# Attention with a gated feed-forward: the value product's two halves are stored apart and added by GpSimd later, and the last stage loads a transposed x

## The edit

In attention, ScalarE copies all 128 rows of the value product at once, and two DMAs store the two halves in two parts of a DRAM tensor. In the last stage both parts are loaded and GpSimd adds them. Attention stores each batch's transposed, split x to DRAM, and the last stage loads it, so that its normalisation, transposes and split go; the last batch of attention no longer prepares an x for it either. The accumulators of the last stage, the x and the value product's loads each get a second buffer.

```diff
@@ SyncE
             def store_o(g, par):
-                sp.wait_ge(o_copied, 2 * g + 2)
+                sp.wait_ge(o_copied, g + 1)
                 sp.sem_inc(ticks, 1)
-                sp.dma_start(heads_out[bass.ds(g * P, P), :], o_s[:, par, :]).then_inc(o_stored[par], 16)
+                for half in range(2):
+                    to = heads_out[half, bass.ds(g * P, P), :].rearrange("(h d) t -> d h t", d=DH)
+                    sp.dma_start(to, o_s[half * DH:(half + 1) * DH, par, :, :]).then_inc(o_stored[par], 16)
@@ step, q == 0
-                    ln.load(sp, x, 0 if part == LAST else b + 1)
+                    if part != LAST:
+                        ln.load(sp, x, b + 1)
+                    sp.dma_start(xT_copy[b], xT[:, :, :, :].bitcast(F32)).then_inc(xT_stored, 16)
                 if part == LAST and q == 3:
                     sp.wait_ge(proj_filled, proj_count(LAST_G, KC))
                     sp.wait_ge(v_filled, LAST_G + 1)
+                    sp.wait_ge(xT_stored, BATCH * 16)
+                    load_xT(0)
@@ last stage
             def load_o(b):
                 for stored in o_stored:
-                    sp.wait_ge(stored, 16 * (b + 1) * PAIRS // 2)
-                sp.dma_start(o_in, rows(heads_out, b, INNER).rearrange("(n p) d -> p n d", p=P)).then_inc(o_loaded, 16)
+                    sp.wait_ge(stored, 2 * 16 * (b + 1) * PAIRS // 2)
+                for half, to in enumerate((o_in[b % 2], o_more[b % 2])):
+                    sp.dma_start(to, rows(heads_out[half], b, INNER).rearrange("(n p) d -> p n d", p=P)).then_inc(o_loaded[b % 2], 16)
+
+            def load_xT(b):
+                sp.dma_start(fx[b % 2].bitcast(F32), xT_copy[b]).then_inc(fx_loaded[b % 2], 16)
...
             def ffn(b, part):
                 if part != FIRST:
                     if part != LAST:
-                        sp.wait_ge(fT_low, b * KD)
+                        sp.wait_ge(gu_filled, b * HT)
                         sp.sem_inc(ticks, 1)
-                        ffn_ln.load(sp, x, b + 1)
+                        load_xT(b + 1)
                     store_y(b - 1)
                     load_xres(b)
                 if part != LAST:
-                    sp.wait_ge(o_split, OT * (b + 1))
+                    if part == FIRST:
+                        for stored in o_stored:
+                            sp.wait_ge(stored, 32 * BATCH * PAIRS // 2)
+                    else:
+                        sp.wait_ge(o_split, OT * b)
                     sp.sem_inc(ticks, 1)
                     load_o(b + 1)
...
             load_o(0)
+            load_xT(1)
             store_o(LAST_G - 1, 0)
             store_o(LAST_G, 1)
@@ GpSimd, last stage
             def ffn(b, part):
-                if part != LAST:
-                    ffn_ln.take_rstd(pool, b + 1)
+                for m in range(OT):
+                    if m == 0:
+                        pool.wait_ge(o_loaded[b % 2], b // 2 * 32 + 32)
+                    pool.tensor_tensor(o_in[b % 2][:, m, :], o_in[b % 2][:, m, :], o_more[b % 2][:, m, :], ALU.add).then_inc(o_whole, 1)
@@ TensorE
-                if q == 2:
+                if q == 2 and part != LAST:
                     transpose_x(part, b, g)
...
-            def ffn_x(b):
-                pe.wait_ge(ffn_ln.done, b)
-                if b == 1:
-                    pe.wait_ge(o_copied, 2 * LAST_G + 2)
-                else:
-                    pe.wait_ge(fT_low, (b - 1) * KD)
-                for k in range(KD):
-                    for n in range(TT):
-                        last = pe.transpose(XT[k][:, n * P:(n + 1) * P], xb[:, n, k * P:(k + 1) * P], ident[:, :])
-                    last.then_inc(fT_filled, 1)
-
             def gate_up(b, m, products):
+                x = fx[b % 2]
+                if m == 0:
+                    pe.wait_ge(fx_loaded[b % 2], b // 2 * 16 + 16)
...
                     elif b == 1:
+                        pe.wait_ge(o_copied, LAST_G + 1)
                     else:
-                        pe.wait_ge(y_done, 2 * b)
+                        pe.wait_ge(y_done, 2 * (b - 1))
@@ ScalarE
-            def copy_o_low(g, both=None):
+            def copy_o(g, both=None):
                 act.wait_ge(o_filled, 2 * g + 2)
-                if g > 0:
-                    act.wait_ge(o_copied, 2 * g)
+                if g >= 2:
+                    act.wait_ge(o_stored[g % 2], (g // 2) * 32)
                 if both is None:
                     both = bank("O", 0)
-                act.activation(o_low[:, :, :], both[DH:P, :, :], ACT.Copy).then_inc(o_low_copied, 1)
+                act.activation(o_s[:, g % 2, :, :], both[:, :, :], ACT.Copy).then_inc(o_copied, 1)
...
             def high_o(b, m):
-                act.wait_ge(o_loaded, b * 16 + 16)
+                act.wait_ge(o_whole, b * OT + m + 1)
...
-                if part != LAST:
-                    high_ffn_x(b + 1)
@@ VectorE
-            def sum_o(g, both=None):
-                if both is None:
-                    both = bank("O", 0)
-                if g >= 2:
-                    dve.wait_ge(o_stored[g % 2], (g // 2) * 16)
-                dve.wait_ge(o_low_copied, g + 1)
-                for h in range(2):
-                    rows = slice(h * DH, (h + 1) * DH)
-                    dve.tensor_tensor(o_s[rows, g % 2, :], both[0:DH, h, :], o_low[:, h, :], ALU.add) \
-                       .then_inc(o_copied, 1)
...
-                if part != LAST:
-                    ffn_ln.take_stats(dve, b + 1)
...
-                if part != LAST:
-                    ffn_ln.scale(dve, b + 1)
...
-                if part != LAST:
-                    low_ffn_x(b + 1)
```

More of the change, by code:

```diff
@@ L148, in there @@
     if kind == "XT":
-        return step % STEPS == 2
+        return step % STEPS == 2 and step // STEPS < BATCH - 1
     return 0 <= g <= LAST_G and (step <= LAST_G or kind in ("O", "Sc", "PT"))
@@ L170, with layer @@
 BEFORE = bank_history()
-def layer(nc, x, W_qkv, w_gate, w_up, w_down, W_out, w_copy, sh, heads_out, out):
+def layer(nc, x, W_qkv, w_gate, w_up, w_down, W_out, w_copy, xT_copy, sh, heads_out, out):
     ctx = ExitStack()
@@ L201, in layer @@
         inv = sb("inv", [P, 2, 4], F32)
-        o_low = sb("o_low", [DH, 2, SEQ], F32)
-        o_s = sb("o_s", [P, 2, SEQ], F32)
+        o_s = sb("o_s", [P, 2, 2, SEQ], F32)
         low_max = sb("low_max", [P, 3], F32)
@@ L222, in layer @@
         y_s = flat_prob[:, 0:1024].rearrange("p (n d) -> p n d", n=TT)
-        o_in = flat_gate[:, 0:2048].rearrange("p (n c) -> p n c", n=OT)
+        flat_v = v_s[:, :, :, :, :, :].rearrange("p b n h a c -> p (b n h a c)").bitcast(F32)
+        o_in = [v.rearrange("p (n c) -> p n c", n=OT)
+                for v in (flat_gate[:, 0:2048], o_s[:, :, :, :].rearrange("p b h t -> p (b h t)"))]
+        o_more = [v.rearrange("p (n c) -> p n c", n=OT)
+                  for v in (flat_T[:, HT * SEQ:HT * SEQ + 2048].bitcast(F32), flat_v[:, 0:2048])]
         h_s = [v[:, 0:HT * SEQ].rearrange("p (n c) -> p n c", n=HT) for v in (flat_T, flat_L)]
@@ L259, in layer @@
         PT_low = sem("PT_low")
-        o_low_copied = sem("o_low_copied")
         o_copied = sem("o_copied")
@@ L279, in layer @@
         xres_loaded = sem("f_xres_loaded")
[L280 to L283, removed]
+        o_loaded = [sem(f"f_o_loaded{i}") for i in range(2)]
+        xT_stored = sem("xT_stored")
+        fx_loaded = [sem(f"f_xT_loaded{i}") for i in range(2)]
         gu_filled = sem("f_gu_filled")
@@ L290, in layer @@
         o_high = sem("f_o_high")
+        o_whole = sem("f_o_whole")
         o_split = sem("f_o_low")
@@ L298, in layer @@
         ln = LayerNorm(nc, ctx, "a", sh, 1, ticks)
-        ffn_ln = LayerNorm(nc, ctx, "f", sh, 1, ticks)
         G, U = [both[:, 0, :] for both in double[0:2]], [both[:, 1, :] for both in double[0:2]]
-        Y, XT = [double[2][:, i, :] for i in range(2)], [double[3][:, i, :] for i in range(2)]
+        Y = [[double[2 + n][:, i, :] for i in range(2)] for n in range(2)]
+        fx = [xT[:, :, :, :], flat_L[:, HT * SEQ:HT * SEQ + 2 * KD * SEQ].rearrange("p (a k c) -> p a k c", a=2, k=KD)]
         def bank(kind, n):
@@ L328, in emptied @@
             if kind == "O":
-                return o_copied, (g - 2) * 2 + 2
+                return o_copied, (g - 2) + 1
             if kind == "proj":
@@ L424, in _ @@
             batches(lambda b, part: run_steps(b, part, step))
-            sp.wait_ge(xT_low, BATCH * KD)
-            ffn_ln.load(sp, x, 1)
             sp.wait_ge(L_ready, after(LAST_G, 2))
@@ L483, in step @@
                 mask_T(g, 0)
-                if q == 1:
+                if q == 1 and part != LAST:
                     ln.take_rstd(pool, b + 1)
@@ L733, in gate_up @@
                         for a, c in products:
-                            last = pe.matmul(bank, w[:, a, k, m * P:(m + 1) * P], xT[:, c, k, :],
+                            last = pe.matmul(bank, w[:, a, k, m * P:(m + 1) * P], x[:, c, k, :],
```

(48 more changed lines are left out.)

## The program it belongs to

```python
xn = _layernorm(x)
# attention: six projections of xn, per head
qu, ku, vu, qc, kc, vc = split(xn @ W_qkv.T)
term1 = where(causal_mask, 0.0, (qc * SCALE) @ vu.T)
lookahead = where(causal_mask, sigmoid((qu * SCALE) @ ku.T), 0.0)
Su = einsum('bhij,bhkj->bhik', term1, lookahead)
scores = where(causal_mask, neg, (qc * SCALE) @ kc.T - silu(Su))
out = (softmax(scores) @ vc) @ W_out.T
# feed-forward on the same xn, integer weights / 127
ffn = (silu(xn @ wg.T) * (xn @ wu.T)) @ wd.T
return x + out + ffn
```

## Baseline

| | |
|---|---|
| median of 3 runs | 1165.88 us (1164.71 to 1166.05) |
| profiled execution | 1163.48 us, span 1161.8 us |
| TensorE matmul busy | 1102.6 us (95%) |
| VectorE busy | 889.6 us (77%) |
| ScalarE busy | 771.6 us (66%) |
| GpSimd busy | 497.8 us (43%) |
| DMA | 43.88 MB, 11.1% of 16 engines' time in the main queue |
| chain that ended last | PE 86%, DVE 7%, ACT 4% |

### Its profile

How to read it: one execution, slowest core, us unless ns; L and a number is a source line. 1 busy time by engine, 2 the same in 40 slices (tenths; PEclk the granted TensorE clock), 3 DMA queues, 4 the chain that set the end, 5 groups by cost and what they waited for, 6 DMA issues and landing times.

```text
span 1161.8 us, 21529 instructions
## 1 busy us (share of the span) xinstructions
PE 1102.6 (95%) x8000; PEld 995.2 (86%) x8000; DVE 889.6 (77%) x1855; ACT 771.6 (66%) x1387; POOL 497.8 (43%) x599
## 2 busy tenths in 40 slices
PE   5899999999999999999999999999999858999998
PEld 4788888888888888888888888888888757999997
DVE  5587787778777877778777777877787778778885
ACT  5577777777777777777777777777777845344443
POOL 0254555455555555555555555555555553000000
PEclk9999999999999999999999999999999979999999
DMA  7000100000000000000000000000000301333332
GB/s 244 1 10 7 32 10 10 11 27 10 11 15 23 10 10 21 18 10 10 28 10 10 10 28 11 10 11 28 10 11 10 128 19 50 121 121 120 99 111 73
DMA packets 30042, 43.88 MB, mean 38 GB/s; under 512 B 1520, under 2 KB 19184, under 8 KB 29936
## 3 DMA queue, kind: packets, MB, share of 16 engines
q1 hardware_dynamic: 29936, 42.47, 11.1%
HBM read 29.88 MB, written 15.47 MB: 39 GB/s over the span
## 4 chain that ended last, share of the span: by engine, by line
PE 86%; DVE 7%; ACT 4%; issue 1%; DMA 0%; POOL 0%; DVEq 0%; ACTq 0%; POOLq 0%
PE X L620 23%; PE X L544 20%; PE X L743 7%; PE X L658 7%; PE X L734 7%; PE X L629 6%; PE X L588 5%; PE X L604 4%; PE X L559 4%; DVE o_s L1182 4%; ACT o_low L922 3%; PE X L574 3%; PE X L535 1%; PE X L722 1%; DVE low_max L1105 0%
## 5 line engine op out<-in xcount | busy, mean ns | idle before, releaser
L620 PE MATMUL X<-L_s,T_s 128*128 128x128 f32 (+3 forms) x1920 | 278.2, 303 | 9.4 <-issue 9.4
L472 POOL TENSOR_SCALAR prob<-prob,inv 128x512 f32<-128x512 f32 (+3 forms) x256 | 278.3, 1104 | 17.4 <-DVE inv L1158 17.4
L620 PEld LDWEIGHTS X<-L_s,T_s 128*128 128x128 f32 x1920 | 266.3, 191 | 19.7 <-issue 9.6
L544 PE MATMUL X<-xT,W 128*128 128x512 f32 x960 | 236.7, 399 | 1.5 <-DVE xT L1194 1.4
L544 PEld LDWEIGHTS X<-xT,W 128*128 128x128 f32 x960 | 178.1, 191 | 41.3 <-DVE xT L1194 1.8
L892 ACT ACTIVATE gate<-X 128x1024 f32<-128x1024 f32 (+1 forms) x96 | 84.7, 883 | 129.6 <-PE X L620 129.6
L1132 DVE SCALAR_TENSOR_TENSOR gate<-gate,X 128x1024 f32<-128x1024 f32 (+1 forms) x96 | 99.5, 1037 | 73.3 <-ACT gate L892 73.3
L900 ACT ACTIVATE prob<-prob,least 128x512 f32<-128x512 f32 (+3 forms) x256 | 141.3, 563 | 8.5 <-DVE least L1146 8.5
L462 POOL TENSOR_SCALAR_AFFINE_SELECT T_s<-T_s 128x512 fp32r<-128x512 f32 x128 | 111.2, 890 | 78.9 <-DVE T_s L1125 78.9
L1125 DVE TENSOR_TENSOR T_s<-X,T_s 128x1024 fp32r<-128x1024 f32 (+1 forms) x96 | 97.5, 1043 | 49.0 <-ACT T_s L878 48.8
L454 POOL TENSOR_SCALAR_AFFINE_SELECT tanh_l<-tanh_l 128x256 f32<-128x256 f32 (+1 forms) x96 | 46.2, 497 | 205.7 <-ACT tanh_l L870 205.7
(11 more groups left out here) (81 smaller groups left out, 1894.4 us busy)
## 6 DMA issues: line engine op xcount, KB each, us to landing
xb<-in_L_attn_x SPq DMA_DIRECT2D x16, 512.0 KB, 4.0
heads_out<-o_s SPq DMA_DIRECT2D x32, 256.0 KB, 2.1
gate<-heads_out SPq DMA_DIRECT2D x8, 1024.0 KB, 5.4
tanh_l<-in_L_attn_x SPq DMA_DIRECT2D x8, 512.0 KB, 4.7
out<-prob SPq DMA_DIRECT2D x8, 512.0 KB, 3.2
W<-w_copy SPq DMA_DIRECT2D x3, 768.0 KB, 8.1
tanh_l<-in_L_attn_W_qkv SPq DMA_DIRECT2D x2, 512.0 KB, 5.2
gate<-in_L_attn_W_qkv SPq DMA_DIRECT2D x2, 512.0 KB, 7.3
```

Source lines behind the costliest of these rows:

```text
L472: last = pool.tensor_scalar(v, v, inv[:, h, w - 1:w], None, ALU.mult)
L544: last = pe.matmul(out, sh.W[:, a, k, cols], xT[:, c, k, :], start=(n == 0), stop=(n == 3 * KD - 1))
L620: last = pe.matmul(both[:, h, at:at + (J + 1) * P], T_s[:, h, a, to:to + P], L_s[:, h, c, WIDE[J + 1]:WIDE[J + 1] + (J + 1) * P], start=(J ...
```

## Expected

The prediction took TensorE to bound both stages, attention and the last; 15.1 + 1 + 9.4 - 1.5 = 24 us off 1165.9 us gave 1142 us, range 1134 to 1150.

## On the chip

New time over old: 0.9832, so faster.

The changed kernel takes 1145.8 us (1145.29 to 1147.11) where the kernel before takes 1165.81 us: a ratio of 0.9832 with a 95% interval of 0.9815 to 0.9849, 20.0 us less by the medians. So the spans show less of the gain than the medians do.

What follows compares the result with a forecast made beforehand.

Steps and rivals of the forecast that it cites:

- All 15.1 us of the wait should go: Attention, 30 pairs: banks emptied about 1.55 us earlier, more than TensorE's 0.50 us wait, so 15.1 us saved.
- VectorE's lighter load gives 1 us in the last pair: Attention's last pair: without the sums, the look-ahead product's 9.4 us wait behind ScalarE and VectorE shrinks by 1 us.
- The transposes cost 7.3 us and a wait of 1.1, and the last batch's 1.0 more: Last stage's 56 transposes, their wait, and 8 transposes in attention's last batch all go: 9.4 us saved.
- Batch 1 is tight, 1.5 us: Last stage, batch 1: halves load only after the last pair's store, and ScalarE stands behind the sum; 1.5 us lost.
- GpSimd and the larger loads lie beside TensorE: Last stage: GpSimd's sums and loads a batch ahead run beside TensorE; queue share grows from 0.32 to about 0.5.
- The strongest way to the other side: Last stage: late loads and sums stall ScalarE; TensorE waits 3.5 us or more in seven batches, giving about 1167 us.

## Review

### Why the prediction was right, and where steps of it missed

The forecast was 1142 us, in a range of 1134 to 1150; 1145.8 us came, 20.0 us less than before instead of 24. The mechanism it named, banks released sooner for a waiting TensorE, is what the runs show. That its size for this came out near was luck, and its term for the last pair was wrong.

**The main cause.** Most of the gain comes from two PSUM banks (PSUM is the memory that TensorE writes its sums to) given back sooner in attention. Before, ScalarE copied half of the value product (1.03 us) and VectorE added twice (1.4 us) before the next scores could use the banks. TensorE stood still, and TensorE sets the time. With one ScalarE copy, a pair of heads takes 28.18 us instead of 28.68 us. The value product's part of the change alone took the kernel from 1165.07 to 1152.67 us. With two additions a pair put back on VectorE as spare work that held no bank the whole change took 1144.1 us, no longer than without them: in the pairs the work removed from VectorE was worth nothing, and the bank was worth all. The rest of the gain is the transposes that the stored x makes needless: with this part alone the kernel went from 1165.07 to 1155.99 us.

**The account in spans** (us, negative is shorter; the stretches are cut at the starts of the value products):

| stretch | forecast | measured |
|---|---|---|
| start-up, to the third pair | 0 | +0.7 |
| 29 pairs of attention, without the transposes of the last batch | -14.6 | -13.4 |
| the last batch's 8 transposes | -1.0 | -0.9 |
| last pair (with the 30th wait) and the drain behind it | -1.5 | +0.8 |
| last stage, to the last matmul | -6.9 | -6.0 |
| last sum and store | 0 | +1.2 |
| sum | -24.0 | -17.6 |

**"All 15.1 us of the wait should go": the size came out near, the step was wrong.** The forecast compared the earlier release (1.55 us; the rows of before give 403.18 less 401.67, 1.51 us) with the wait (0.50 us) and found nothing else in the way. There was something: the first projection of a pair needs a bank of the first scores, and VectorE's two reductions of 0.69 us begin only when those scores are done. With TensorE earlier at this place, it met that wait, 7.0 us in 29 pairs. And the old wait was worth more than its row said. With the new wait removed too, by computing those scores ahead of a look-ahead group, a pair took 27.90 us and the kernel 1136.35 us. So 0.78 us a pair was to be had (28.68 less 27.90), where the matmul row of before showed 0.50. The last pair, which has no projections and so no second wait, shows the same price directly: TensorE ran out of work 7.22 us after the start of the value product in that step before (935.12 less 9.44 less 918.46) and 6.46 us in the changed kernel (921.24 less 9.96 less 904.82), 0.76 us sooner. The weight-load row of the same wait showed more, 28.2 us over 30 pairs, 0.94 each:

```profile
  PEld X L604: 28.2, 30
```

The true loss lay between the two rows. The forecast mis-sized the wait and left out the second one, and the two misses nearly cancelled, by luck: some 23 us (0.78 x 30) were there to be had, and about 8 (0.28 x 29) of them went into the second wait.

**"VectorE's lighter load gives 1 us in the last pair": wrong.** The last pair's product waits for a chain through ScalarE and VectorE, and the forecast took it to start earlier without the sums. It starts with the reduction of the scores, and that waits for TensorE. Before, the reduction began 5.37 us after the start of the value product (923.83 less 918.46), after it 5.30 us (910.12 less 904.82). The whole chain, from the start of the value product to that of the waiting product, took 16.66 us before and 16.42 after: 0.24 us less in place of 1. TensorE came to it 0.76 us sooner, and so the wait grew from 9.44 to 9.96 us. Here the earlier bank was worth next to nothing too, as TensorE only waited longer further on. Behind it the same 48 matmuls took 9.51 us against 8.71; in their first 5 us the mean granted clock was 0.50, the lower level of 1.2 GHz, against 0.64, part of the time at 2.4 GHz. TensorE had been idle for 10.0 and 9.4 us ahead of them. The two rows, before and after:

```profile
935.12 8.71 PE L620 MATMUL X<-L_s,T_s 128*128 128x512 f32 x48 [9.44 <-issue]
```

```profile
921.24 9.51 PE L637 MATMUL X<-L_s,T_s 128*128 128x512 f32 x48 [9.96 <-DVE L_s L1119]
```

When the clock came back differs from run to run. With the stored x alone, after the same 9.44 us of waiting as before, the 48 matmuls took 9.22 us; in the three other kernels, after 9.85 to 9.96 us, they took 9.32, 9.66 and 9.82. So most of the 0.80 us is no effect of the change: the profile of before had the earliest return of the six. Whether the longer wait adds to it stays open. In the start-up the first 18 projection matmuls took 7.00 us against 6.32, and 6.36 us in the changed kernel with the scores moved forward, whose start-up is the same program. That difference is chance.

**"The transposes cost 7.3 us and a wait of 1.1, and the last batch's 1.0 more": right, too large.** With the stored x alone the last stage shortened by 6.9 us and the last batch of attention by 0.9: 7.8 us in place of 9.4. The forecast took the busy time of the 56 transposes, 1.04 us for 8. In the steady flow 8 of them held the chain 0.87 us, and a batch shortened by 0.82 us on average: 0.89 and 0.76 in turn, as the gate and up products of every second batch ran a little slower (3.73 us for 16 of them against 3.66). Why they did stays open. The record of a single one is long, 272 ns on average, but they overlap: 0.87 / 8 is 109 ns each. The Trainium skill, page "TensorE: Matmul & The Clock Gate", Part 4: PE-mode transpose, gives about 275 ns for a 128x128 transpose in a kernel's context (it names bf16; here it is fp32); the rows agree with that for the record (272 ns), and show that the record is not the price.

**"Batch 1 is tight, 1.5 us": right, about 1 us.** Its halves can be loaded only after the last pair's store. The chain of the changed kernel goes right through them (start, us, what):

```profile
971.81 3.26 DMA heads_out<-o_s
...
975.62 7.69 DMA v_s<-heads_out
...
983.38 1.30 POOL o_s L512
984.71 0.64 ACT qc_s L963
```

and TensorE waits once in this batch, 0.36 us by the matmul's row and 0.57 us by the weight load's. With the stored x alone, so without GpSimd's sums and the second half's load, the stretch from the last value product to the last matmul shortened by 6.9 us; in the changed kernel by 6.0, so this part cost 0.9 us.

**"GpSimd and the larger loads lie beside TensorE": right.** The additions take 1.29 us each (median) and the loads of both halves land after 8 to 10 us. From batch 2 on TensorE had no gap at all, at a DMA share of 0.52, as forecast (about 0.5). The batch itself is shorter than the 26 us that the forecast took, 23.3 us before and 22.5 after, and there is still room. That loading a batch ahead is what hides the loads is likely, not shown: no run loads them later. The strongest way to the other side, TensorE waiting 3.5 us or more in each batch behind late loads and sums, did not come up. The Trainium skill, page "PSUM — Partial Sum Buffer", Summary: rules for kernel authors, says that GpSimd cannot take an operand in PSUM. The kernel agrees in form: the copy goes to SBUF first and GpSimd adds only there. No run here tried the other way.

**The end.** The last store landed 4.8 us after its issue, in place of 3.5 us, which makes up the 1.2 us of the last row of the account. It was 4.3 to 4.8 us in the four other kernels. There is one profile of before only, so whether the change or chance made the difference stays open.

### What to carry to other kernels

When a busy engine waits for a buffer, ask first what stands between the last read and the release, and do only the copy there; the arithmetic can follow on another engine, from the copy. Before booking the whole wait as gain, list what the engine wants next and when that is free: here a second wait stood close behind the first and took a third of what there was to gain (8 of 23 us). Work taken off VectorE at a place where it itself waited for TensorE was worth nothing here, and putting it back as spare work is a cheap way to show it.

### What the runs showed of the hardware

- A ScalarE copy out of PSUM of 1024 elements a partition took 1.02 us with 64 partitions and 1.03 us with 128. Twice the rows cost nothing.
- The idle time recorded ahead of a matmul (0.50 us a pair) was less than what the wait cost, and that ahead of its weight load (0.94 us) was more; the pairs shortened by 0.78 us when both waits were gone, and in the last pair TensorE came through 0.76 us sooner.
- TensorE's clock came back at different times after the same wait: 48 matmuls behind 9.44 us of idle time took 8.71 us in one kernel and 9.22 in another.
- A VectorE instruction with two SBUF inputs (SBUF is the on-chip memory of the tiles; 512 elements a partition) can take longer while GpSimd is adding. In the last stage of the changed kernel one of 32 subtractions took 1.11 us in place of 0.69, and five of 48 fused products took 0.93 to 1.81 us, where none of the 48 before took over 0.69; three others that started during additions kept 0.68 to 0.69 us, and the longest addition took 1.84 us in place of 1.29. One such meeting:

```profile
1043.59 5.48 POOL L512 TENSOR_TENSOR gate<-gate,T_s 128x512 f32<-128x512 f32 x4 [17.24 <-DMA T_s<-heads_out]
...
1044.86 1.81 DVE L1200 SCALAR_TENSOR_TENSOR L_s<-tanh_l,T_s 128x512 fp32r<-128x512 f32 x1 [0.70 <-ACT T_s L957]
```

The Trainium skill, page "GPSIMD Engine Reference", section 1. Specifications, has GpSimd's SBUF interfaces shared with VectorE, with contention where a VectorE instruction has two SBUF inputs. These instructions agree. From batch 2 on TensorE had no gap in spite of them.
